# Issuing a gather in front of a scatter in the routed stage of an expert layer

### What does this kernel compute?

```python
shared = silu(x @ shared_gate_w) * (x @ shared_up_w) @ shared_down_w
logits = x @ router_w                      # 2048 rows, 8 experts
top_val, top_idx = top_k(logits, 2)
probs[t, top_idx] = sigmoid(top_val)
xin = probs.T[:, :, None] * x[None]
gu = einsum('etd,edf->etf', xin, gate_up_w)      # d = 512, f = 512
gate, up = split(gu, 2, axis=-1)
expert_out = einsum('eti,eid->etd', silu(gate) * up, down_w)
return x + shared + expert_out.sum(axis=0)
```

### Which lines change?

In GpSimd's loop over the jobs, the two calls change places. Their own code, the waits included, stays as it is.

```diff
             pool.wait_ge(st_trash, 16)
             for n in range(TILES, JOBS):
-                scatter(n)
                 if n + XS < JOBS:
                     gather(n + XS)
+                scatter(n)
             for n in range(JOBS - XS, JOBS):
                 pool.wait_ge(add_y[n % XS], 16 * ((n - TILES) // XS + 1))
```

### Where does the old version spend its time?

The page is one execution under the profiler, slowest core; times in us unless marked ns, Lnnn a source line. Parts: engine busy times, 40 slices in busy tenths (PEclk is TensorE's granted clock), DMA queues, the critical chain, the costliest instruction groups (busy, mean ns, idle before and its releaser), DMA issues.

```text
span 405.2 us, 6411 instructions
## 1 busy us (share of the span) xinstructions
PE 331.8 (82%) x1627; PEld 215.8 (53%) x1627; DVE 216.3 (53%) x449; ACT 175.5 (43%) x370; POOL 214.7 (53%) x198
## 2 busy tenths in 40 slices
PE   3868999999999640268888898979989899999882
PEld 1325766767676420236555565655656556566550
DVE  1747888989886879603433443334433244444241
ACT  2566766666666340014433343434334333434330
POOL 0688997767664529130444535544355544535533
PEclk9968999999999955559999999999999999999998
DMA  7956786565536240140545555446554555555535
GB/s 197 316 174 181 235 258 197 195 197 194 199 140 183 105 129 0 32 107 0 99 66 100 106 104 97 69 100 105 106 101 72 103 98 101 106 104 86 97 57 78
DMA packets 29762, 50.60 MB, mean 125 GB/s; under 512 B 5472, under 2 KB 9312, under 8 KB 29728
## 3 DMA queue, kind: packets, MB, share of 16 engines
q0 software_dynamic: 9008, 21.66, 29.4%
q1 hardware_dynamic: 19232, 27.99, 21.5%
q10 hardware_dynamic: 1488, 0.54, 0.6%
HBM read 30.45 MB, written 19.73 MB: 124 GB/s over the span
## 4 chain that ended last, share of the span: by engine, by line
DMA 21%; PE 19%; issue 17%; POOL 17%; DVE 11%; ACT 7%; POOLq 2%; DVEq 2%; ACTq 2%
DMA xg<-xn_rows,jgather 11%; DMA out_rows<-y,jscatter 8%; POOL gu_lo L347 6%; PE bank L888 4%; PE bank L893 3%; PE bank L896 3%; POOL rstd L324 3%; POOL dn_lo L347 2%; DVEq L806 2%; DVE OB L762 2%; POOLq L418 2%; PE bank L921 2%; POOL out_rows L431 2%; PE bank L999 2%; DVE y L816 2%
## 5 line engine op out<-in xcount | busy, mean ns | idle before, releaser
L431 POOL DMA_INDIRECT out_rows<-y,jscatter x39 | 62.0, 1590 | 114.2 <-DVE y L816 52.7
L807 DVE SCALAR_TENSOR_TENSOR h<-bank,xg,h 128x256 f32<-128x256 f32 x39 | 18.9, 484 | 109.5 <-ACT h L567 69.6
L896 PE MATMUL bank<-gu_hi,x_lo 128*128 (+1 forms) x220 | 70.7, 443 | 0.0
L888 PE MATMUL bank<-gu_hi,x_hi 128*128 (+1 forms) x220 | 65.4, 420 | 2.7 <-ACT x_hi L492 2.4
L921 PE MATMUL bank<-dn_hi,h_lo 128*128 (+1 forms) x110 | 45.5, 495 | 18.0 <-DVE h_lo L645 18.0
L347 POOL TENSOR_TENSOR gu_lo<-stage,gu_hi 128x1024 bf16<-128x1024 f32 x18 | 44.2, 2457 | 27.7 <-ACT gu_hi L479 27.6
L893 PE MATMUL bank<-gu_lo,x_bf 128*128 (+1 forms) x220 | 58.4, 389 | 0.0
L412 POOL DMA_INDIRECT xg<-xn_rows,jgather x39 | 41.5, 1065 | 19.8 <-issue 11.6
L567 ACT ACTIVATE h<-bank,xg 128x256 f32<-128x256 f32 x39 | 18.5, 474 | 73.1 <-PE bank L896 73.1
L888 PEld LDWEIGHTS bank<-gu_hi,x_hi 128*128 128x128 f32 x220 | 39.7, 193 | 18.4 <-issue 11.4
L896 PEld LDWEIGHTS bank<-gu_hi,x_lo 128*128 128x128 f32 x220 | 42.0, 191 | 13.1 <-issue 0.6
(11 more groups left out here) (127 smaller groups left out, 491.9 us busy)
## 6 DMA issues: line engine op xcount, KB each, us to landing
stage<-in_L_ffn_gate_up_w SPq DMA_DIRECT2D x16, 512.0 KB, 3.9
xin<-in_x SPq DMA_DIRECT2D x16, 256.0 KB, 4.3
xn_rows<-xn SPq DMA_DIRECT2D x16, 256.0 KB, 3.9
stage<-in_L_ffn_down_w SPq DMA_DIRECT2D x8, 512.0 KB, 3.7
out_rows<-x SPq DMA_DIRECT2D x16, 256.0 KB, 4.3
out_rows<-zeros POOLq DMA_DIRECT2D x1, 1024.0 KB, 5.0
ctx_in<-in_ctx SPq DMA_DIRECT2D x1, 768.0 KB, 8.7
xg<-xn_rows,jgather POOLq DMA_INDIRECT x39, 4.2
```

Of the source, the lines that this page charges most:

```text
L431: g.indirect_dma_start(out=out, out_offset=bass.IndirectOffsetOnAxis(ap=jscatter[:, n - TILES:n - TILES + 1], axis=0), in_=y[:, r, :], in_ ...
L888: tn.matmul(ps_g(n)[:], x_hi[:, n % TS, k, :], gu_hi[:, e, k, :], start=(k == 0), stop=False)
L896: last = tn.matmul(ps_g(n)[:], x_lo[:, n % TS, k, :], gu_hi[:, e, k, :], start=False, stop=(k == KC - 1))
```

### What were the times without the change?

| | |
|---|---|
| time before, median of 3 runs | 408.21 us (407.48 to 408.9) |
| time of the profiled execution | 406.97 us |
| its span in the trace | 405.2 us |
| TensorE matmul busy | 331.8 us (82%) |
| VectorE busy | 216.3 us (53%) |
| GpSimd busy | 214.7 us (53%) |
| ScalarE busy | 175.5 us (43%) |
| mean granted TensorE clock | 0.938 |
| first and last start of a gather | 171.5 us, 382.8 us |
| first and last start of a scatter | 191.56 us, 399.25 us |

### What happened to the run time?

New time over old: 0.9481, so faster.

The changed kernel takes 387.65 us (median of 4 runs, 386.47 to 388.39) against 407.85 us for the kernel before on the same chip (406.18 to 408.9): the ratio is 0.9481, with a 95% interval of 0.9439 to 0.9524. That is 20.2 us less. The profiled execution has a span of 384.7 us, 20.5 us less than before, at a granted clock of 0.935 (0.938 before).

The account below looks back on a forecast made before the run. With the gather wait mostly gone, TensorE's 4.97 us iteration and GpSimd's cycle (4.50 us at shortest) were taken to bound the later stage, at 5.0 us a job; 408.2 - 12.6 gives about 396 us, between 390 and 402.5.

Parts of the forecast that it names:

- which loop held the stage: Routed stage: closed loop of y, scatter, gather and transpose makes TensorE wait for gathered rows, 18.8 us before its transposes.
- nearly all of the gather wait: TensorE, routed stage: each gather lands a whole job earlier than its transpose needs; nearly all gather wait should go.
- the gather holds nothing back: GpSimd's stream: the moved gather needs h of job n, written before y of job n-1, so it holds no scatter back.
- the floor: TensorE, routed stage: one iteration without a gather wait took 4.97 us, considered as what bounds after the change.
- the first seven scatters wait for each other whatever the gathers do, and I expect nothing there: Opening of the routed stage: the first seven scatters wait for each other regardless of gathers, so no gain expected there.
- 12.6 us from 31 scatter intervals at 5.0 instead of 5.41 us: Eighth scatter to last: 31 intervals in 167.6 us would take 155 us at 5.0 us each, 12.6 us less.
- scatters slowed by an earlier gather in the same queue: Shared DMA queue: with the gather earlier, each serial scatter lands some 0.4 us later; chance of a slower kernel 0.06.
- The way to 411 us: Strongest slower case: serial scatters land some 0.4 us later and scatters hold the later stage, about 411 us; slower 0.06.

### Why was the prediction right or wrong?

**The cause.** In the old order each gather stood behind a scatter in GpSimd's stream, and so behind that scatter's waits and its issue of 1.59 us. The rows of a job landed just too late for TensorE's transposes, which stood still for 18.8 us in the routed stage. With one gather moved to the front of the first scatter, every later one is a job ahead; the waits for rows vanish, and TensorE runs almost without a gap at 4.97 us a job (before: 5.51). The new order for the first seven jobs alone shortened the span of the trace by 5.8 us, from the eighth on alone by 15.2 us, and for all jobs by 20.5 us.

**Right: which loop held the stage.** The prediction named the loop y, scatter, gather, transpose, and said that nearly all of the gather wait would go. It did: no wait of TensorE for gathered rows is left. With the gather only put ahead of the scatter's DMA, still behind its waits, the kernel took 395.04 us, against 391.49 us with the gather ahead of both, each from the eighth job on, and 406.58 us for the kernel before beside them. So most of what was to be had there came from passing the scatter's DMA (its issue, and a landing 3.4 us after the gather's start instead of 4.3), and the rest from passing its waits.

**Right: the gather holds nothing back.** The prediction said that the wait for h in front of the gather would be met already. Only the first moved gather waited (9.19 us, for h of the first job, before any scatter could start), and the first scatter began at 191.52 us against 191.56 before.

**Right: the floor.** The 4.97 us that TensorE had needed for one iteration without a gather wait became the pace of the whole stage: 28 jobs in 139.26 us.

**Wrong: "the first seven scatters wait for each other whatever the gathers do, and I expect nothing there".** The scatters did keep their pace, roughly (37.77 us from the first to the eighth, 40.09 before). But the time of TensorE in the opening isn't set by the scatters. It is set by the gathers behind them, and those became gathers of one job later. TensorE drew a job ahead: the eleventh job's transposes began at 227.70 us instead of 233.29, 5.6 us earlier. In the trace before, 6.0 us of PE's gather wait lay in front of 230 us. With the new order for these seven jobs alone, the kernel took 403.67 us, against 406.58 us before, and its span was 5.8 us shorter. Even the eighth scatter, from which the prediction counted, began at 229.29 us instead of 231.65, 2.4 us earlier and not at the same time.

**Wrong in size: 12.6 us from 31 scatter intervals at 5.0 instead of 5.41 us.** From the eighth scatter to the last it took 378.84 - 229.29 = 149.55 us after the change, 18.1 us less than before, or 4.82 us an interval. Two things were off. The 5.0 us is TensorE's pace from job to job, and that pace was 5.51 us before (154.31 / 28), so its stage had 15.0 us to give; the 5.41 us that it was set against is an average over scatters, with the short end of the stage in it, where the last y came 2.8 us behind the one before. VectorE's copies of y, from the eighth to the last, ran from 230.13 to 397.66 us before and from 225.79 to 377.19 us after. That is 167.5 and 151.4 us, 16.1 us less. And the scatters aren't bound to TensorE's pace: after the change the eighth began 2.8 us behind the end of its copy of y (0.8 us before), the last only 1.0 us (0.9 before). This backlog of the opening was worked off, which gave the other 2 us. Closer was the prediction's own reading that nearly all of the 18.8 us of wait would go; 408.2 - 18.8 is 389 us. Counted on TensorE, the gain is 5.6 + 15.0 = 20.6 us, which is what the span lost (20.5). The forecast of 396 us was thus about 8 us too high, and the time lay below its range of 390 to 402.5.

**Not borne out: scatters slowed by an earlier gather in the same queue.** The way to 411 us asked for serial scatters that land later. The seven intervals of the opening were shorter in sum than before. The trace after doesn't tell the landings; with the new order for the first seven jobs alone, the scatters between 192 and 232 us landed 4.7 us after their start (median of those that the trace tells), against 4.9 us before.

### What carries over to other kernels?

Where two kinds of transfers alternate in one stream, swapping them in the loop moves just one of them to the front, and every later one stands a whole iteration earlier: ask what the stage gains from that lead, in its opening too. Work out the gain on the engine that is to become the limit, from its own pace with and without the wait; the transfers behind it may lag at first and catch up, as long as buffers hold what waits for them. A load that the limiting engine needs next shouldn't stand behind a store that waits for the end of the same pipeline.

### What did the runs show of the hardware?

A stretch of 139 us ran with PE busy for 138.35 us, its granted clock at 1.00, while the two indirect DMAs of each job took the DMA engines to a share of 0.62 (0.54 in the corresponding stretch before). The denser traffic cost TensorE nothing that this trace shows, and the scatters' pace did not fall either.

A gather that began 0.3 us after a scatter's row had ended landed 4.3 us after its start (median of 28 in the kernel before, from 232 us on). With the gather put between a scatter's waits and its DMA, it landed after 3.4 us (median of 13).
